# Later stages of a graph network kernel: 15 accumulator addresses per load, h split in five portions, and a batch one unit later on TensorE

**Profiler page.** How to read it: one execution, slowest core, us unless ns; L and a number is a source line. 1 busy time by engine, 2 the same in 40 slices (tenths; PEclk the granted TensorE clock), 3 DMA queues, 4 the chain that set the end, 5 groups by cost and what they waited for, 6 DMA issues and landing times.

```text
span 1227.2 us, 19579 instructions
## 1 busy us (share of the span) xinstructions
PE 683.4 (56%) x3836; PEld 423.9 (35%) x3837; DVE 798.3 (65%) x2217; ACT 553.9 (45%) x1486; POOL 517.2 (42%) x565
## 2 busy tenths in 40 slices
PE   2676777777777777777768443432314733231322
PEld 1533444444444444444435432221312622121311
DVE  6299999999999999999998843223223433222133
ACT  3266666666666666666665253342113533332200
POOL 3376666666666666666776057200000375000000
PEclk9589888888888888888887666665566666665665
DMA  2111111111111111111111020000000000000000
GB/s 91 21 24 23 22 21 21 21 21 21 21 21 21 21 21 21 21 21 21 23 26 21 1 63 13 5 0 1 1 1 0 17 14 11 1 1 0 1 1 13
DMA packets 27953, 21.21 MB, mean 17 GB/s; under 512 B 12490, under 2 KB 26965, under 8 KB 27800
## 3 DMA queue, kind: packets, MB, share of 16 engines
q0 software_dynamic: 16800, 8.64, 4.6%
q1 hardware_dynamic: 9724, 10.17, 3.4%
q10 hardware_dynamic: 1372, 1.82, 0.5%
HBM read 18.96 MB, written 1.61 MB: 17 GB/s over the span
## 4 chain that ended last, share of the span: by engine, by line
DVE 42%; DVEq 26%; issue 24%; PE 6%; DMA 1%; SPq 0%; ACT 0%; ACTq 0%
DVEq L1175 18%; DVE prod L1068 7%; DVE acc L1185 7%; DVE column_hot L1105 6%; DVE row_hot L1103 4%; DVE prod L1065 3%; DVE msg L1079 3%; DVEq L1185 2%; DVE prod L1062 2%; DVEq L1030 2%; DVE dprod L1042 1%; DVE msg L1090 1%; DVE z_d L1048 1%; PE psum L858 1%; PE psum L895 1%
## 5 line engine op out<-in xcount | busy, mean ns | idle before, releaser
L490 POOL DMA_INDIRECT gath<-table,src_slot x425 | 411.5, 968 | 254.5 <-ACT src_slot L561 124.9
L1185 DVE TENSOR_TENSOR acc<-acc,psum 96x20 f32 (+3 forms) x510 | 85.9, 168 | 322.1 <-issue 264.9
L858 PE MATMUL psum<-piece,parts 125*128 125x260 bf16 x750 | 142.3, 374 | 251.8 <-DVE piece L1168 230.5
L681 ACT CAST piece<-adjacency 128x1300 bf16 (+1 forms) x120 | 144.3, 1271 | 227.5 <-PE psum L858 227.5
L630 ACT CAST adjacency<-psum 128x500 f32 (+3 forms) x225 | 116.9, 519 | 201.8 <-PE psum L801 199.4
L858 PEld LDWEIGHTS psum<-piece,parts 125*128 125x128 bf16 x750 | 96.3, 132 | 296.7 <-DVE piece L1168 237.9
L1079 DVE TENSOR_REDUCE msg<-prod 125x240 f32<-125x1920 f32 x85 | 182.1, 2143 | 1.0
L788 PE MATMUL psum<-w,hid 64*125 64x256 f32 x850 | 171.2, 429 | 0.0
L801 PE MATMUL psum<-column_hot,row_hot 125*128 125x500 bf16 (+1 forms) x375 | 137.4, 438 | 44.1 <-DVE column_hot L1105 42.9
L786 PE MATMUL psum<-bias_rows,bias_ones 64*125 64x256 bf16 x425 | 88.3, 344 | 112.9 <-DVE prod L1068 112.9
L1105 DVE TENSOR_SCALAR column_hot<-columns,key 125x500 bf16<-125x500 int16 (+1 forms) x375 | 128.3, 342 | 0.0
(11 more groups left out here) (139 smaller groups left out, 644.6 us busy)
## 6 DMA issues: line engine op xcount, KB each, us to landing
gath<-table,src_slot POOLq DMA_INDIRECT x425, 2.4
ef<-in_ef_t_dram SPq DMA_DIRECT2D x85, 46.9 KB
ef<-in_ef_t_dram SPq DMA_DIRECT2D x85, 31.2 KB
batch_rows<-table,batch_src POOLq DMA_INDIRECT x100, 2.4
table<-h ACTq DMA_DIRECT2D x3, 390.6 KB
inv_deg<-inv_row SPq DMA_DIRECT2D x1, 1171.9 KB, 7.4
sh_all<-in_sh_dram SPq DMA_DIRECT2D x1, 830.1 KB
x<-in_x_dram SPq DMA_DIRECT2D x1, 390.6 KB
```

The source lines that it names most:

```text
L490: pool.indirect_dma_start(out=gath[r][:, t, :], out_offset=None, in_=tables[0], in_offset=bass.IndirectOffsetOnAxis(ap=src_slot[r][:, t:t ...
L681: nc.scalar.copy(piece[p][:, :, :], adjacency[:, bass.ds(u * UNIT, UNIT), p * PIECE * CW: (p + 1) * PIECE * CW]).then_inc(act_pieces[ph - ...
L858: last = nc.tensor.matmul(applied_ps[c], parts[:, p * PIECE + b, :], piece[p][0:TILE, :, b * CW:(b + 1) * CW], start=(p == 0 and b == 0), ...
L1185: vec.tensor_tensor(to, to, windows[0:rows, g, off:off + w], ALU.add).then_inc(sem_of[ph - 1], 1)
```

**Old kernel.**

- median of 3 runs: 1228.71 us (1228.27 to 1229.39)
- the profiled execution's own time: 1229.46 us
- its span in the profile: 1227.2 us
- VectorE busy: 798.3 us (65%)
- TensorE busy: 683.4 us (56%)
- ScalarE busy: 553.9 us (45%)
- chain that ended last: DVE, DVEq, issue, PE: 42%, 26%, 24%, 6%
- chain, line 1175 on VectorE's sequencer (DVEq): 18%
- line 1185, the 510 adds to `acc`: 85.9 us busy, 322.1 us idle before them
- granted TensorE clock, mean: 0.732

**Computes.**

```python
def _mean_aggregate(x, src, dst, num_nodes):
    summed = segment_sum(x[src], dst, num_segments=num_nodes)
    deg = segment_sum(jnp.ones((src.shape[0],), x.dtype), dst, num_segments=num_nodes)
    return summed / jnp.maximum(deg, 1.0)[:, None]

def _sage_conv(x, src, dst, W_l, b, W_r):
    return _mean_aggregate(x, src, dst, x.shape[0]) @ W_l + b + x @ W_r

h = jnp.maximum(_layernorm(x), 0.0)
x = x + _sage_conv(relu(_sage_conv(h, src, dst, W1_l, b1, W1_r)), src, dst, W2_l, b2, W2_r)
```

**Change tried.** Instead of three addresses per group inside the adds, the 15 of a unit are loaded by one call, `places`, ahead of the wait for TensorE. The split of `h` into bf16 parts is done in five portions, and TensorE's first unit waits for each portion apart. The clearing of the unused columns of `parts`, the degrees and their reciprocal come before the second layer norm. On TensorE the batch stands after unit 12, on ScalarE its index copy after unit 13, and on VectorE the widening for unit 13 stands ahead of the batch.

```diff
@@ ScalarE
-                over_units(act, unit, lambda copy_next=copy_next: over_batches(act, n_pass, copy_next), BEFORE + 1)
+                over_units(act, unit, lambda copy_next=copy_next: over_batches(act, n_pass, copy_next), BEFORE + 2)
@@ TensorE
                         for p in range(PIECES):
+                            if not again and c == 0:
+                                pe.wait_ge(parts_ready[ph - 1], p + 1)
...
-                    pe.wait_ge(parts_ready[ph - 1], 1)
-                    over_units(pe, apply, lambda sum_batch=sum_batch: over_batches(pe, n_pass, sum_batch))
+                    over_units(pe, apply, lambda sum_batch=sum_batch: over_batches(pe, n_pass, sum_batch), BEFORE + 1)
@@ VectorE
+                        vec.tensor_scalar(degree[:, a:z], got[:, :, DEG], 1.0, None, ALU.max)
                         scalars = x[:, a:z, 0:MUL]
...
-                        vec.tensor_scalar(degree[:, a:z], got[:, :, DEG], 1.0, None, ALU.max)
+                    vec.memset(parts[:, :, ROWS:128], 0.0)
+                    vec.reciprocal(inv[:, :], degree[:, :]).then_inc(inv_ready, 1)
                     layernorm_relu(1, xc, sq)
-                    vec.reciprocal(inv[:, :], degree[:, :]).then_inc(inv_ready, 1)
+                    dve.wait_ge(h_ready[1], 1)
                 else:
                     top, mid, lowest = (parts[:, :, k * FEAT:(k + 1) * FEAT] for k in range(PARTS))
-                    vec.memset(parts[:, :, ROWS:128], 0.0)
-                    dve.wait_ge(h_ready[1] if ph == 1 else y_ready, 1)
-                    done(vec.tensor_copy(top, h[:, :, :]))
-                    done(vec.tensor_tensor(xc[:, :, :], h[:, :, :], top, ALU.subtract))
-                    done(vec.tensor_copy(mid, xc[:, :, :]))
-                    vec.tensor_tensor(lowest, xc[:, :, :], mid, ALU.subtract).then_inc(parts_ready[ph - 1], 1)
+                    if ph == 2:
+                        dve.wait_ge(y_ready, 1)
+                    for p in range(PIECES):
+                        a, z = p * PIECE, (p + 1) * PIECE
+                        done(vec.tensor_copy(top[:, a:z, :], h[:, a:z, :]))
+                        done(vec.tensor_tensor(xc[:, a:z, :], h[:, a:z, :], top[:, a:z, :], ALU.subtract))
+                        done(vec.tensor_copy(mid[:, a:z, :], xc[:, a:z, :]))
+                        vec.tensor_tensor(lowest[:, a:z, :], xc[:, a:z, :], mid[:, a:z, :], ALU.subtract
+                                          ).then_inc(parts_ready[ph - 1], 1)
...
-                        for g in range(UNIT):
-                            _, at = nc.values_load_multi_w_load_instructions(
-                                row[0:1, bass.ds((g0 + g) * NQ, NQ)], engines=(mybir.EngineType.DVE,), min_val=0,
-                                max_val=NODES)
-                            for q, (tiles, off, w) in enumerate(QS):
-                                m = g * NQ + q
-                                if after is not None and m == 0:
-                                    dve.wait_ge(*after)
-                                elif before is not None or m:
-                                    dve.wait_ge(sem_of[ph - 1], (0 if before is None else before) + m)
-                                to = acc[0:rows, bass.ds(at[q], w)]
-                                vec.tensor_tensor(to, to, windows[0:rows, g, off:off + w], ALU.add
-                                                  ).then_inc(sem_of[ph - 1], 1)
+                    def places(row, g0):
+                        _, at = nc.values_load_multi_w_load_instructions(
+                            row[0:1, bass.ds(g0 * NQ, ADDS)], engines=(mybir.EngineType.DVE,), min_val=0,
+                            max_val=NODES)
+                        return at
+
+                    def add_windows(windows, rows, at, sem_of, before, ph=ph):
+                        for m in range(ADDS):
+                            g, (tiles, off, w) = m // NQ, QS[m % NQ]
+                            if before is not None:
+                                dve.wait_ge(sem_of[ph - 1], before + m)
+                            elif m:
+                                dve.wait_ge(sem_of[ph - 1], m)
+                            to = acc[0:rows, bass.ds(at[m], w)]
+                            vec.tensor_tensor(to, to, windows[0:rows, g, off:off + w], ALU.add
+                                              ).then_inc(sem_of[ph - 1], 1)
...
-                        if not (known and u == UNITS - 1):
+                        if not (known and u in (BEFORE, UNITS - 1)):
                             widen(u + 1, True)
+                        at = places(q_row0, u * UNIT)
                         dve.wait_ge(applied[ph - 1], u * PIECES + PIECES)
                         if known and u == BEFORE:
-                            add_windows(applied_ps[c], ROWS, q_row0, u * UNIT, late_added, None,
-                                        (batch_sums[ph - 1], batch_adds))
+                            dve.wait_ge(batch_sums[ph - 1], batch_adds)
+                            add_windows(applied_ps[c], ROWS, at, late_added, None)
...
                         for k in range(HALVES):
                             before = dve.snap(nb * (HALVES * ADDS) + ((BATCHES - 2) * HALVES + k) * ADDS)
+                            at = places(q_row, v * BATCH + k * UNIT)
                             dve.wait_ge(batch_summed[ph - 1], nb * HALVES + k)
-                            add_windows(batch_ps[k], FEAT, q_row, v * BATCH + k * UNIT, batch_sums, before)
+                            add_windows(batch_ps[k], FEAT, at, batch_sums, before)
...
-                    over_units(dve, unit, lambda batch=batch, move=move: over_batches(dve, n_pass, batch, move))
+                    def middle(batch=batch, move=move, widen=widen):
+                        widen(BEFORE + 1, True)
+                        over_batches(dve, n_pass, batch, move)
+                    over_units(dve, unit, middle)
```

More of the change, by code:

```diff
@@ L1169, in widen @@
                                                                       3 * PIECE * CW]).then_inc(dve_pieces[ph - 1], 1)
-                    def add_windows(windows, rows, row, g0, sem_of, before, after=None, ph=ph):
-                        for g in range(UNIT):
-                            _, at = nc.values_load_multi_w_load_instructions(
-                                row[0:1, bass.ds((g0 + g) * NQ, NQ)], engines=(mybir.EngineType.DVE,), min_val=0,
-                                max_val=NODES)
-                            for q, (tiles, off, w) in enumerate(QS):
-                                m = g * NQ + q
-                                if after is not None and m == 0:
-                                    dve.wait_ge(*after)
-                                elif before is not None or m:
-                                    dve.wait_ge(sem_of[ph - 1], (0 if before is None else before) + m)
-                                to = acc[0:rows, bass.ds(at[q], w)]
-                                vec.tensor_tensor(to, to, windows[0:rows, g, off:off + w], ALU.add
-                                                  ).then_inc(sem_of[ph - 1], 1)
+                    def places(row, g0):
[13 more added lines that the diff above has]
+                                              ).then_inc(sem_of[ph - 1], 1)
                     dve.wait_ge(counts_kept, n_pass * (KEPT * NQ))
@@ L1198, in _, with unit, batch @@
                     batch_adds = dve.snap(n_pass * (BATCHES * HALVES * ADDS))
-                    def unit(u, c, again, ph=ph, widen=widen, add_windows=add_windows):
+                    def unit(u, c, again, ph=ph, widen=widen, add_windows=add_windows, places=places):
                         known = isinstance(u, int)
-                        if not (known and u == UNITS - 1):
+                        if not (known and u in (BEFORE, UNITS - 1)):
                             widen(u + 1, True)
+                        at = places(q_row0, u * UNIT)
                         dve.wait_ge(applied[ph - 1], u * PIECES + PIECES)
                         if known and u == BEFORE:
-                            add_windows(applied_ps[c], ROWS, q_row0, u * UNIT, late_added, None,
-                                        (batch_sums[ph - 1], batch_adds))
+                            dve.wait_ge(batch_sums[ph - 1], batch_adds)
+                            add_windows(applied_ps[c], ROWS, at, late_added, None)
                         elif known and u > BEFORE:
-                            add_windows(applied_ps[c], ROWS, q_row0, u * UNIT, late_added, (u - BEFORE) * ADDS)
+                            add_windows(applied_ps[c], ROWS, at, late_added, (u - BEFORE) * ADDS)
                         elif known and u == 0:
-                            add_windows(applied_ps[c], ROWS, q_row0, 0, sums_added, None)
+                            add_windows(applied_ps[c], ROWS, at, sums_added, None)
                         else:
```

(4 more changed lines are left out.)

**Forecast.** The prediction took VectorE's sequencer, with its address loads in the two later stages, to bound the kernel. Its terms summed as 1228.7 - 11 - 8 - 4 = 1206 us, range 1180 to 1218.

**After the run.** Faster: a run takes 4.1% less time than it did.

| | before | after |
|---|---|---|
| median | 1229.05 us | 1178.61 us (1178.34 to 1178.84, 4 runs) |
| ratio, with its 95% interval | | 0.9592 [0.9573, 0.9610] |
| span in the profile | 1227.2 us | 1176.1 us |
| adds to `acc`: idle time before them | 322.1 us | 276.0 us |
| packets of the instruction queue q14 | 42 | 32 |

What follows compares the result with a forecast made beforehand.

Steps and rivals of the forecast that it cites:

- the forecast terms: Savings in the two later stages: 11 us in looped units and batch halves, 8 us before batches, 4 us in unit 0.
- Which engine sets the pace: In the two later stages VectorE's sequencer sets the pace through its address loads; TensorE and ScalarE have slack.
- The time of a load of 15: On VectorE's sequencer: 0.22 us for each further value, so 3.38 us for 15, against 3.73 us for five loads of three.
- a load of 15 that costs little more than one of three: Faster tail on VectorE: 2.6 us saved in each of 34 units and halves, ending near 1125 us; no separate chance given.
- A looped unit (3 to 11) loses 0.5 us: On VectorE: 0.35 us less loading plus four address computations saved; 18 looped units and 4 batch halves give 11 us.
- The unrolled units gained nothing: In the 12 unrolled units, losing the overlap of a load with the last add cancels the gain.
- The loads beside TensorE, 8 us in the batch and 4 us in unit 0: VectorE's loads run beside TensorE instead of waiting: 4 us per batch and about 2 us per unit 0, each twice.
- The portions of h, counted as nothing: Splitting h starts TensorE earlier, but its third piece waits for VectorE's widening, a microsecond later; counted as no gain.
- its looped unit (13.13 us): The time of one looped unit in the kernel before, from which the prediction took its saving per looped unit.

**Why the prediction was wrong.**

The main cause of the measured gain of 50.4 us is the one load of 15 addresses on VectorE's sequencer, in each unit of five groups and each half of the batch of the two later stages (ph 1 and ph 2). It brought what the rows of the kernel before allowed to be worked out, some 21 us, and two things that the prediction had no term for: 10 of the 34 new loads take less than half the time of the others because of where their addresses begin (19.4 us, of which 15.7 us by a run), and the loop of the last stage (ph 2) no longer fetches its instructions anew (10 us). Without either one of the two the time would have stayed inside the forecast range (1180 to 1218 us); with both it was 1178.61 us.

| part of the gain | us | from |
|---|---|---|
| 8 unit loads that begin at a multiple of 16 bytes | 15.7 | with all units' loads at other addresses the kernel took 1194.26 us |
| 2 batch halves that do | 3.7 | 2 x 1.84 us by the rows, not tried in a run |
| no fetching anew of the loop's instructions in ph 2 | 10.0 | the old kernel with this loop moved by 64 places took 1219.03 us |
| what is left: the forecast terms, less the portions' cost | 21.0 | 50.4 less the rows above |

**Which engine sets the pace: right.** The prediction said that VectorE's sequencer does, and that TensorE and ScalarE have slack. Loads four bytes apart in their start address alone moved the kernel by 55.6 us (1194.26 against 1138.69 us).

**The time of a load of 15: this is the step that failed.** The prediction took this term from the loads of one (306 ns) and three (745 ns) as a straight line, 3.38 us, for every unit. 24 of the 34 loads take 3.39 us. The other 10 take 1.55 us, 1.84 us less: their addresses begin at a multiple of 16 bytes. Nothing in the old kernel showed this, as its 170 loads of three words all took 739 to 766 ns, wherever they began. That it is the start address, and not the unit's place in the program, is shown by two runs: with every unit's addresses four bytes behind such a multiple the kernel took 1194.26 us, with every unit's at one 1138.69 us. The prediction did name a load of 15 that costs little more than one of three, with an end near 1125 us, but as a tail outside its range, for all loads and with no condition on the address. (Its own terms, 34 x 2.6 us below 1206 us, give 1118 us there, not 1125 us.) The Trainium skill, in "Runtime: NRT & Kernel Launch", section "Instruction fetch mechanics", gives about 200 ns per register for a TENSOR_LOAD, even in bulk, of the loads that the runtime adds around a kernel. The 3.39 us come near it (226 ns each); the 1.55 us do not (103 ns each), and here the measurement decides.

**A looped unit (3 to 11) loses 0.5 us: somewhat more.** With no unit's addresses at such a start, a looped unit took 12.60 us against 13.31 us in ph 1 of the old kernel: 0.71 us, so 12.8 us for the 18 looped units, where 9 us were counted for them (11 us with the halves of the batch). The reason given, fewer address computations and one load for five, fits these numbers, but no run tried the two apart. The unrolled units gained nothing, as forecast: in ph 1 of the changed kernel unit 1 took 12.37 us instead of 12.26 us and unit 2 took 12.28 us instead of 12.15 us.

**The loads beside TensorE, 8 us in the batch and 4 us in unit 0: right in kind, a little high.** With the loads put back behind the wait the kernel took 1187.85 us, 9.2 us more. The idle time ahead of a batch's first add grew by 4.0 us, as forecast, the whole batch by 3.6 us, and unit 0 by 1.9 us of the forecast 2 us. In looped units the order of load and wait made no difference (109.8 us for the nine of ph 1 either way), since nothing is waited for there.

**The portions of h, counted as nothing: they cost.** The prediction saw that TensorE's third piece waits for VectorE's widening behind all portions, but gave the delay of a microsecond no term. 20 operations of 160 columns take 0.32 us each where 4 of 800 columns take 0.99 us, so the split grows from 4.0 to 6.5 us; TensorE starts 2.7 us earlier and then waits: its third piece comes 8.2 us after the start of the split instead of 6.3 us. With h split in one go and the old order of the batch the kernel took 1174.82 us, 3.8 us less.

**The last stage's loop: not seen.** The old kernel spent 116.9 us on eight looped units in ph 2 and 106.5 us on the same eight in ph 1. The two gaps of 2.8 us behind the loop's branch stood in the chain of waits, under "issue", and the prediction took its looped unit (13.13 us) from one unit of ph 1 alone. Moving the loop by 64 instructions took these 10 us away from the old kernel. In the two turns with the gaps the instruction queue moved 10 packets; with the loop moved, and in the changed kernel, it moved none there. The loop of the changed kernel runs 245 instructions per turn of three units instead of 269 by the trace, and stands elsewhere; which of the two spares it the fetching was not told apart. The Trainium skill, "Runtime: NRT & Kernel Launch", "Instruction fetch mechanics", says that a taken branch whose target is not in the small window of instruction memory must wait until it is fetched; the trace agrees, with three packets of the instruction queue within 6 us at the first gap.

Of the 21.0 us left in the table, 9.2 us (loads ahead of the wait), 12.8 us (looped units) and -3.8 us (portions and order) make 18.2 us; the other 2.8 us have no run of their own. (The four batch halves would make them if each gained 0.71 us like a looped unit; that is not shown.) The forecast for these same terms was 23 us, so without the two causes that it had no term for, the kernel would have come out inside the forecast range. That this sum came so near is in part luck: 3.8 us more in the looped units stood against 2.8 us less from the loads beside TensorE and 3.8 us lost to the portions.

**What to carry to other kernels.**

Where a sequencer's address loads set the pace, load many in one instruction, and let each batch of addresses begin at a multiple of 16 bytes; a padding word per batch of 15 was worth 40 us here beyond the change. Compare equal loops of one kernel before taking a step time from one of them: a difference between twins is a cost that the code does not show, such as instructions fetched anew at a branch. Before splitting a stage into portions to start a consumer earlier, look for what the consumer needs next from the same engine, since it comes later by the portions' overhead.

**What the runs showed of the hardware that was not expected.**

- A register load of 15 words on VectorE's sequencer takes 1.55 us where it starts at a multiple of 16 bytes and 3.39 us at 4, 8 or 12 bytes past one. With loads of three words no such difference was seen (739 to 766 ns).
- A loop of 269 instructions per turn on VectorE costs 13.31 us per unit at one place of the program and 14.61 us at another; the difference comes with stops of 2.8 us behind the branch and 2 us behind the next widening, and with 10 more packets on the instruction queue. The ph 2 loop lost all of it when it was moved by 64 instructions.
- Sixty-four empty instructions without a semaphore were not in the program that ran: the profile counted 19,579 instructions with them and without, and the time was the same (1228.87 us).
